# An adaLN transformer block on eight cores: second phase rebuilt around transposing and adding transfers

**Profile.** One profiled execution on the slowest core, in us unless ns is written; L12 is line 12 of the kernel. 1 busy time (PEld: TensorE's weight loads), 2 busy tenths in 40 slices (PEclk: granted clock), 3 DMA queues, 4 the chain that ended last, 5 costly groups with the idle time before them and its releaser, 6 DMA issues.

```text
span 534.2 us, 5901 instructions; the slowest of 8 cores (524.2 to 534.2 us)
## 1 busy us (share of the span) xinstructions
PE 403.4 (76%) x2048; PEld 188.0 (35%) x2048; DVE 290.9 (54%) x478; ACT 258.4 (48%) x362; POOL 155.2 (29%) x156
## 2 busy tenths in 40 slices
PE   0454678988899983889302979999899997999295
PEld 0211243444445441344101434444344443444042
DVE  4564746452294667653103746566466674655774
ACT  0822568774742321993302672456734667331431
POOL 2000505130074300000102234434344443444264
PEclk9986679889999996999755998999999999899699
DMA  7999999969957899000011021112211122112002
GB/s 232 338 336 296 330 341 331 329 236 306 333 182 268 254 266 362 33 1 2 0 40 39 1 79 42 77 40 79 80 42 78 39 80 79 41 78 80 0 39 118
DMA packets 15452, 79.13 MB, mean 148 GB/s; under 512 B 2368, under 2 KB 2368, under 8 KB 9280
## 3 DMA queue, kind: packets, MB, share of 16 engines
q1 hardware_dynamic: 13392, 71.94, 39.7%
q0 software_dynamic: 2032, 6.84, 4.4%
HBM read 70.36 MB, written 8.41 MB: 147 GB/s over the span
## 4 chain that ended last, share of the span: by engine, by line
PE 40%; DMA 27%; ACT 14%; DVE 9%; issue 6%; POOL 3%; SPq 1%; POOLq 0%; DVEq 0%; ACTq 0%
PE pb L901 14%; PE pb L959 11%; PE pb L938 9%; DMA stage<-wmod_b 8%; DMA wa<-wmod_a 5%; DVE junk L592 4%; DMA rows<-gbb_c 4%; DMA rows<-gws_c 3%; PE pb L877 2%; DMA stage<-ffn_w 2%; DMA silr<-c_row 2%; DMA stage<-wo 2%; DMA stage<-wu 2%; ACT rn L779 2%; PE pb L947 1%
## 5 line engine op out<-in xcount | busy, mean ns | idle before, releaser
L592 DVE SCALAR_TENSOR_TENSOR junk<-stage,silr 128x1024 f32<-128x1024 f32 x32 | 53.6, 1675 | 52.7 <-DMA stage<-wmod_b 52.1
L959 PE MATMUL pb<-fq,xqT 128*128 128x512 bf16 x256 | 63.6, 397 | 23.5 <-ACT xqT L815 12.8
L517 POOL TENSOR_TENSOR xr<-xr,h 128x512 f32<-128x512 f32 x30 | 49.1, 1641 | 54.2 <-DVE h L694 54.2
L901 PE MATMUL pb<-h,wq_s 128*128 128x512 bf16 x256 | 63.2, 392 | 0.0
L901 PE MATMUL pb<-h,wu_s 128*128 128x512 bf16 x256 | 60.8, 385 | 0.0
L877 PE MATMUL pb<-wv_s,h 128*128 128x512 bf16 x256 | 60.6, 391 | 0.0
L938 PE MATMUL pb<-wo_s,u_s 128*128 128x512 bf16 x256 | 57.7, 379 | 1.3 <-DVE u_s L632 1.3
L877 PE MATMUL pb<-wk_s,h 128*128 128x512 bf16 x208 | 50.0, 399 | 0.0
L809 ACT ACTIVATE xq<-h,cst,rs 128x1024 f16<-128x1024 f32 x16 | 19.8, 1237 | 56.9 <-DVE rs L688 56.9
L959 PEld LDWEIGHTS pb<-fq,xqT 128*128 128x128 bf16 x256 | 25.4, 101 | 56.3 <-issue 17.3
L627 DVE SCALAR_TENSOR_TENSOR q_s<-rn,pb 128x512 bf16<-128x512 f32 x32 | 21.9, 685 | 41.6 <-ACT rn L782 41.6
(11 more groups left out here) (92 smaller groups left out, 585.1 us busy)
## 6 DMA issues: line engine op xcount, KB each, us to landing
stage<-wmod_b SPq DMA_DIRECT2D x16, 1024.0 KB, 8.4
xr<-x_tm SPq DMA_DIRECT2D x24, 512.0 KB, 6.2
wa<-wmod_a SPq DMA_DIRECT2D x8, 1024.0 KB, 25.5
out_tm<-xr SPq DMA_DIRECT2D x16, 512.0 KB, 2.6
stage<-wk SPq DMA_DIRECT2D x4, 1024.0 KB, 22.4
stage<-wv SPq DMA_DIRECT2D x4, 1024.0 KB, 20.3
xr<-x_tm POOLq DMA_DIRECT2D x8, 512.0 KB, 11.9
stage<-wq SPq DMA_DIRECT2D x4, 1024.0 KB, 11.0
```

The lines of the kernel that those rows point to most:

```text
L517: pool.tensor_tensor(out=halves(x, hf), in0=halves(x, hf), in1=halves(h2[g % 4], hf), op=ALU.add).then_inc(s_sum, 1)
L592: t = dve.scalar_tensor_tensor(out=junk[:], in0=stage[n % SR][:, 1024 * d:1024 * d + 1024], scalar=1.0, in1=silr[:], op0=ALU.mult, op1=ALU ...
L901: t = pe.matmul(pb[BANK[s]][:], w[:, dc, 128 * ec:128 * ec + 128], h1[:, i, dc], start=(dc == 0), stop=(dc == NC - 1))
L959: t = pe.matmul(pb[BANK[s]][:], xqT[g % 2][:, ic], halves(fq[:, ic], hf), start=(ic == 0), stop=(ic == NC - 1))
```

**Timings so far.**

| | before |
|---|---|
| time, median of 3 runs | 536.15 us (534.19 to 536.16) |
| profiled execution: its time, its slowest core's span | 535.74 us, 534.2 us |
| spans of the cores | 524.2 to 534.2 us |
| TensorE matmuls busy | 403.4 us (76% of the span) |
| VectorE, ScalarE, GpSimd busy | 290.9, 258.4, 155.2 us |
| TensorE busy in 240 to 300 us | 28.25 of 60 us |
| TensorE busy in 300 to 500 us | 179.66 of 200 us |
| TensorE busy in 500 to 534 us | 20.95 of 34 us |

**Reference program.**

```python
mod = (silu(c) @ wmod).reshape(8, 6, 1, -1)           # c 8x1024, wmod 1024x6144
sa, ca, ga, sb, cb, gb = (mod[:, j] for j in range(6))
ga = (2 * (ga >= 0) - 1) * maximum(abs(ga), 0.25)     # gb the same
h = layernorm(x) * (1 + ca) + sa                       # x 8x2048x1024, float32
q, k = relu(h @ Wq.T) / 8, relu(h @ Wk.T) / 8          # 16 heads of 64
v, u = h @ Wv.T, silu(h @ Wu.T)
o = srms_norm(q @ (k.T @ v)) * u                       # per head, no softmax
x = x + ga * (o @ Wo.T)
h = layernorm(x) * (1 + cb) + sb
# FFN: h by token and weight by output channel rounded to -128..127, scales amax/127
x = x + gb * ((h_q @ w_q.T) * h_scale * w_scale + bias)
```

**Modification.** FFN weights and tokens are now turned by transposing transfers of the SP queue, in bfloat16 after a subtraction on VectorE; TensorE's turns and ScalarE's copies go. The FFN product of a group follows two groups behind its Wo product instead of one, and in a group units of 128 channels and half products alternate (unit, Wo half, unit, Wo half, unit, FFN half, unit, FFN half). Products of phase two share five PSUM banks instead of four. All output rows but the last group's are first filled with the bias row, and GpSimd's queue then adds x and later the FFN result to them in DRAM. The scale vectors go through DRAM on the SP queue, ahead of the fills and of the first token turn. Wo is scaled by VectorE, not GpSimd; all eight FFN weight roundings stand in phase two.

```diff
 NC = 8
 HALF = 1536.0
 UP = 1024.0
-RATE = 0.7
+RATE = 0.62
 XR = 5
 SR = 3
 
...
@@ -33,11 +33,9 @@
     mods.append(("row", 0))
     for c in range(4):
         mods += [("piece", 1, c), ("cast", "wu", c)]
-    mods.append(("row", 1))
     for c in range(4):
         mods += [("wo", c), ("piece", 2, c)]
-    mods += [("row", 2)] + [("piece", 3, c) for c in range(4)] + [("row", 3)]
-    mods += [("fround", ec) for ec in range(3)]
+    mods += [("row", 1)] + [("piece", 3, c) for c in range(4)] + [("row", 3)]
     out = [("xh", g) for g in range(4)] + [("tp", 0, c) for c in range(4)]
     for dc in range(NC):
         out += [("wa", dc), ("kc", dc)]
@@ -97,27 +95,28 @@
     for n in range(16):
         out += x_unit(0, n)
         if n % 2:
-            out.append(("fturn", n // 2))
-        ec = {0: 3, 1: 4, 3: 5, 5: 6, 7: 7}.get(n)
-        if ec is not None:
-            out.append(("fround", ec))
-    out.append(("scales",))
+            out.append(("fround", n // 2))
+        if n % 2 and n > 1:
+            out.append(("fturn", n // 2 - 1))
+    out += [("fturn", 7), ("scales",)]
     for g in range(12):
         i, j = divmod(g, 4)
         x = [x_unit(i + 1, n) for n in range(4 * j, 4 * j + 4)]
-        out += x[0] + [("w", g, 0), ("w", g, 1)]
+        out += x[0] + [("w", g, 0)]
         out += [("turn", g - 1)] if g else []
-        out += [("norm", g)] + x[1]
-        out += [("f", g - 1, 0)] if g else []
-        out += [("mod2", g)] + x[2]
-        out += [("f", g - 1, 1)] if g else []
-        out += [("quant", g)] + x[3]
-    for what, g in (("w", 12), ("turn", 11), ("norm", 12), ("f", 11), ("w", 13), ("mod2", 12), ("quant", 12),
-                    ("norm", 13), ("w", 14), ("mod2", 13), ("quant", 13), ("turn", 12), ("norm", 14), ("f", 12),
-                    ("mod2", 14), ("turn", 13), ("quant", 14), ("w", 15), ("norm", 15), ("f", 13), ("mod2", 15),
-                    ("turn", 14), ("quant", 15), ("f", 14), ("turn", 15), ("f", 15)):
+        out += x[1] + [("w", g, 1), ("norm", g)] + x[2]
+        out += [("f", g - 2, 0)] if g > 1 else []
+        out += [("mod2", g)] + x[3]
+        out += [("f", g - 2, 1)] if g > 1 else []
+        out += [("quant", g)]
+        out += [("addx", g - 1), ("again", g + 4)] if g else []
+    for what, g in (("w", 12), ("turn", 11), ("norm", 12), ("addx", 11), ("f", 10), ("mod2", 12), ("quant", 12), ("w", 13),
+                    ("norm", 13), ("addx", 12), ("turn", 12), ("f", 11), ("mod2", 13), ("quant", 13), ("w", 14), ("norm", 14),
+                    ("addx", 13), ("turn", 13), ("mod2", 14), ("quant", 14), ("w", 15), ("norm", 15), ("addx", 14),
+                    ("addx", 15), ("turn", 14), ("f", 12),
+                    ("mod2", 15), ("quant", 15), ("f", 13), ("turn", 15), ("f", 14), ("f", 15)):
         out += [(what, g, hf) for hf in range(2)] if what in "wf" else [(what, g)]
-    return out
+    return [s for s in out if s[0] != "again" or s[1] < NG]
 
 
...
-BANK = OPEN | {s: 4 + n % 3 for n, s in enumerate(RING_A)} | {s: (4, 5, 6, 3)[n % 4] for n, s in enumerate(RING_B)}
+BANK = OPEN | {s: 4 + n % 3 for n, s in enumerate(RING_A)} | {s: (4, 5, 6, 3, 7)[n % 5] for n, s in enumerate(RING_B)}
...
-            for g in range(NG):
-                key = NG + g
-                if g == NG - 1:
-                    sp.wait_ge(s_sumv, 2)
-                else:
-                    sp.wait_ge(s_sum, 2 * g + 2)
-                sp.dma_start(out=bass.AP(d_out, g * 128 * D, [[D, 128], [1, D]]), in_=xr[key % XR][:]
-                             ).then_inc(d_out_[key % XR], 16)
-                if g + XR < NG:
-                    sp.wait_ge(*out_landed(g))
-                    sp.dma_start(out=xr[key % XR][:], in_=bass.AP(d_x, (g + XR) * 128 * D, [[D, 128], [1, D]])
-                                 ).then_inc(d_xs[key % XR], 16)
-            for g in range(NG - XR, NG):
-                sp.wait_ge(*out_landed(g))
+            for s in B:
+                if s[0] == "fturn":
+                    ec = s[1]
+                    if ec == 0:
+                        sp.wait_ge(s_kp, 32)
+                    sp.wait_ge(s_fb, ec + 1)
+                    sp.dma_start_transpose(out=fq[:, :, 128 * ec:128 * ec + 128], in_=wib[ec % 4][:]
+                                           ).then_inc(d_fq[ec % 4], 16)
+                elif s[0] == "scales":
+
+                    sp.wait_ge(s_gbs, 2)
+                    for j in range(2):
+                        sp.dma_start(out=bass.AP(d_rows[2], j * D, [[1, 128], [128, NC]]), in_=gb2_c[:, j],
+                                     allow_slow_non_contiguous=True).then_inc(d_spill[2], 16)
+                    sp.wait_ge(d_spill[2], 32)
+                    sp.wait_ge(s_fold, NC)
+                    sp.wait_ge(s_acc, 32)
+                    sp.dma_start(out=rows2[:], in_=bass.AP(d_rows[2], 0, [[0, 128], [1, 2 * D]])).then_inc(d_row[2], 16)
+                    sp.wait_ge(d_row[2], 16)
+                    for j in range(4):
+                        for g in range(4 * j, min(4 * j + 4, NG - 1)):
+                            sp.dma_start(out=bass.AP(d_out, g * 128 * D, [[D, 128], [1, D]]), in_=row_gbb
+                                         ).then_inc(d_fill[j], 16)
+                elif s[0] == "turn":
+                    g = s[1]
+                    sp.wait_ge(s_xi, g + 1)
+                    if g >= 2:
+                        sp.wait_ge(s_fp, NTH["f", g - 2, 1])
+                    sp.dma_start_transpose(out=xqT[g % 2][:], in_=xqb[g % 2][:]).then_inc(d_xqT[g % 2], 16)
+                elif s[0] == "again":
+                    g = s[1]
+                    sp.wait_ge(*x_added(g - XR))
+                    sp.wait_ge(s_r2, NTH["norm", g - XR])
+                    sp.wait_ge(s_hc, g - XR + 1)
+                    sp.dma_start(out=xr[(NG + g) % XR][:], in_=bass.AP(d_x, g * 128 * D, [[D, 128], [1, D]])
+                                 ).then_inc(d_xs[(NG + g) % XR], 16)
+            x = xr[(2 * NG - 1) % XR]
+            for hf in range(2):
+                sp.wait_ge(s_sum, hf + 1)
+                sp.dma_start(out=bass.AP(d_out, (NG - 1) * 128 * D + 512 * hf, [[D, 128], [1, 512]]),
+                             in_=halves(x, hf)).then_inc(d_last, 16)
+            for g in range(NG - 5, NG - 1):
+                sp.wait_ge(*y_added(g))
+            sp.wait_ge(d_last, 32)
...
-                elif s[0] == "wo":
-                    c = s[1]
-                    n = STAGE[s]
-                    if c == 0:
-                        pool.wait_ge(d_row[0], 16)
-                        pool.wait_ge(s_wa, 2 * NC)
-                    pool.wait_ge(*st_landed(n))
-                    for d in range(2):
-                        pool.tensor_tensor(out=wo[:, 2 * c + d], in0=stage[n % SR][:, 1024 * d:1024 * d + 1024],
-                                           in1=row_g[:], op=ALU.mult).then_inc(s_fold, 1)
+                elif s[0] == "row" and s[1] == 0:
...
                 if s[0] == "scales":
-                    pool.wait_ge(s_gbs, 2)
-                    pool.wait_ge(s_fold, NC)
-                    pool.wait_ge(s_acc, 32)
-                    row_through(3, gws_c, row_g)
-                    row_through(4, gbb_c, row_gbb)
+                    continue
...
-                elif s[0] == "quant":
-                    g = s[1]
-                    x = xr[(NG + g) % XR]
-                    pool.wait_ge(s_hc, g + 1)
-                    if g == 0:
-                        pool.wait_ge(d_row[4], 16)
-                    pool.tensor_tensor(out=x[:], in0=x[:], in1=row_gbb[:], op=ALU.add).then_inc(s_xb, 1)
-                elif s[0] == "f" and s[1] < NG - 1:
-                    g, hf = s[1:]
-                    x = xr[(NG + g) % XR]
+                elif s[0] == "addx":
+                    g = s[1]
+                    if g % 4 == 0:
+                        pool.wait_ge(d_fill[g // 4], 16 * (4 if g < 12 else 3))
+                    if g < NG - 1:
+                        pool.wait_ge(s_x1, NTH["w", g, 1])
+                        pool.dma_start(out=bass.AP(d_out, g * 128 * D, [[D, 128], [1, D]]), in_=xr[(NG + g) % XR][:],
+                                       accum_op=ALU.add).then_inc(d_ax[(NG + g) % XR], 16)
+                    else:
+                        pool.wait_ge(s_hc, NG)
+                        pool.tensor_tensor(out=xr[(NG + g) % XR][:], in0=xr[(NG + g) % XR][:], in1=row_gbb, op=ALU.add
+                                           ).then_inc(s_xb, 1)
+                elif s[0] == "f" and s[2] == 1 and s[1] < NG - 1:
+                    g = s[1]
+                    pool.wait_ge(*x_added(g))
                     pool.wait_ge(s_y, NTH[s])
-                    if hf == 0:
-                        pool.wait_ge(s_xb, g + 1)
-                    pool.tensor_tensor(out=halves(x, hf), in0=halves(x, hf), in1=halves(h2[g % 4], hf),
-                                       op=ALU.add).then_inc(s_sum, 1)
```

(154 more changed lines are left out.)

37 lines of the change are left out of this document (14 added, 23 removed).

**Estimate beforehand.** TensorE was taken as the bound from 300 to 500 us, waits before and after. Terms of 8, 5, 15 and another 8 us made 36 us off, 8 us were given back: 508 us, range 488 to 531 us.

**Outcome.** New time over old: 0.942, so faster.

| | before | after |
|---|---|---|
| median time | 535.68 us | 505.05 us, ratio 0.942 [0.938, 0.947] |
| span of the profiled slowest core | 534.2 us | 504.6 us |
| TensorE matmuls busy | 403.4 us | 387.8 us (36 of 1,856 records missing) |
| ScalarE, GpSimd busy | 258.4, 155.2 us | 233.7, 76.3 us |
| first attention output begins | 209.03 us | 194.77 us |

The account below looks back on a forecast made before the run.

Parts of the forecast that it names:

- So the stall moves rather than goes; I count 5 us off: Scale vectors, group 0: its FFN product waits instead for the first token turn, 55 to 75 us behind them; 5 us off.
- The seam: Between the phases: three weight roundings now stand behind the first attention output instead of ahead of it; 8 us off.
- The groups: Turns' 9.8 us of matmuls leave TensorE, and its 12.8 us of waits for ScalarE's copies mostly go; 15 us off.
- another 8 us: Last four groups: the better order takes this off, less what the last adding transfer costs.
- The 8 us given back: Allowance added to the time for adding and transposing transfers, of which no row has a price.
- The other side: Slow transposing or adding transfers: 16 groups each wait 4 us for buffers, plus the stall; about 550 us; slower 0.10.

**Why the prediction came out right.**

**The main cause.** Two vectors' trips through DRAM no longer hold GpSimd. Before, GpSimd went through them one after the other, 16.0 and 18.9 us, the second norm of group 0 stood behind that in its list, and TensorE stood still for 30.1 us. In the kernel before with only these trips moved to SP's queue, both at once, the time fell from 543.6 to 514.3 us and that wait to 4.1 us; in the changed kernel with only the trips put back on GpSimd, it rose from 510.6 to 532.2 us. So 22 to 29 us hang on this one move, queue and overlap together. Everything else in the change is worth 4 to 11 us net, by which of the two comes first. These runs were on a chip where the trips were longer: 21.4 and 21.3 us in the kernel before with late roundings. Their 7.9 us more are just what the kernel before took more there (543.6 against 535.7 us), so on the chip of the prediction the move should be worth about 20 us; that is an estimate.

**Total, 508 us predicted, 505.05 us measured.** That the total came so close is luck: its terms were off on both sides and cancelled. By the profiled cores the seam of the two phases gave 14.3 us (8 predicted), the place of the vectors 17.9 us (5), the groups 16.7 us (15), and the last four groups lost 19.3 us (a gain of 8 predicted). 3.5 us of the second and of the last are only the FFN product of one group, which the new order puts off to the end.

**The step that failed most: "So the stall moves rather than goes; I count 5 us off".** It said that TensorE, no longer held by the vectors' trips, would wait nearly as long for the first turn behind them. The first half was right: the FFN product of group 0 began 57.8 us behind the vectors (from 231.4 to 289.2 us; the estimate was 55 to 75 us), after a wait of 20.4 us for a turn behind 15 fills, and with the fills moved behind the turns that wait went and 11.9 us came off. The size was wrong, by a factor of three by the trace (14.4 us without the product put off) and of four by the move undone (21.6 us). The trips overlap almost wholly, 20.4 us for both instead of 34.9 us in turn, where little overlap was assumed, and so the turn came at the near end of the estimate. By the step's own sum (52 us behind before, with 17 us less work done) 57.8 us behind gives 11 us off; how the rest parts stays open.

**The seam, 8 us predicted.** The first attention output came 14.3 us earlier, but the reason given, three weight roundings out of its way, carries little alone: with the roundings late and all else as before the kernel took 538.96 against 543.6 us, and that output came 6.0 us earlier. A wait of 10.8 us for the k.T v blocks went, and 5.7 us came back as TensorE waiting to turn the late weights. Without turns on TensorE that wait has no place; that the two changes need each other is argued from these traces, not run. A second reason was overlooked: beside GpSimd's scaling of Wo, VectorE's multiply-and-sum over a 128x1024 tile took a mean of 1675 ns; with the scaling on VectorE itself, 1224 ns, 14.4 us less over 32 of them, all of it in the four that ran beside GpSimd's Wo products. What that alone is worth stays open.

**The groups, 15 us predicted.** The size was right: from the Wo product of group 3 to that of group 12 it took 131.1 us instead of 147.8, 16.7 us less. The waits for ScalarE's copies went, and TensorE was busy for 119.25 of 120 us. What the turns off TensorE, the distance of two groups and the fifth bank are worth singly was not run.

**The tail, "another 8 us" off predicted.** Wrong side: from the Wo product of group 12 to the end 74.5 us instead of 55.2, 19.3 us more, with one product more to do. The step took the order as what sets the tail, and priced the adding transfer only as a last landing. With plain stores in place of the adding transfers, and nothing else changed, the kernel took 484.05 instead of 510.63 us, and its tail 50.5 instead of 74.6 us: adding costs 26.6 us, nearly all in the tail. There adding transfers and turns are in flight together, the turn of group 11 took 16.6 us instead of 4.4, and no units are left for TensorE to do meanwhile. The turns put ahead of the reloads brought 8.6 us, and the wait went to the next turn. Without the adding the order would have paid: 50.5 us is 4.7 us less than before. The 8 us given back for transfers that no row priced were the right thought, a third of the size.

**The other side, every group waiting 4 us, about 550 us.** It did not happen, and its sum does not come out: sixteen waits of 4 us on top of 508 us would be 572 us. From 296 to 420 us turns landed in 4.2 to 5.7 us and adding transfers in 5.7 to 9.4 us, and the two groups of distance covered both. It was near, though. In this stretch each turn stood behind a reload of x that waits until an adding transfer has landed, and so the two did not meet: for the 4.3 us of the turn issued at 412.48 us GpSimd's queue moved nothing. With the turns put ahead of the reloads they took 6.6 to 8.5 us in the same stretch.

**What to carry to other kernels.**

Look at what a busy queue's owner does next: an engine that waits for its own transfer holds everything behind it in its list, and moving two vectors of 1,024 numbers to an idle queue, both at once, was worth more than the rest of the rebuilt phase. A new mechanism is hidden only as long as other work stands beside it; price it in the tail, where nothing does. And a sum of terms that hits the total proves none of them: measure the largest one alone, and undo it alone.

**What the runs showed of the hardware.**

- Adding transfers choke turns that are in flight with them. From 420 us on the median turn took 4.0 us beside plain stores and 8.1 us beside adding ones, in single cases 16.6 and 26.1 us. While the turn of 16.6 us ran, the DMA engines showed a share of 0.98 to 1.31 and moved 88 to 98 GB/s (445 to 455 us). The Trainium skill (DMA: Bandwidth & Descriptors, Rules for kernel authors) says that a transpose next to ordinary DMAs needs nothing. That is said of keeping transfers apart so that the data stays right, and the page gives no time for the two side by side; beside plain stores the runs here show no price, beside adding transfers they do.
- The way of 1,024 elements of 4 bytes to DRAM took 16.0 to 21.6 us alone, and two at once 15.5 to 23.6 us, while the load of both as rows on all partitions, 1 MB, took 5.6 us in the changed kernel: their time is not that of bytes. The Trainium skill (same page and section) says that a strided last dimension becomes one descriptor per element, which fits.
- GpSimd held VectorE up. Before, VectorE's multiply-and-sum beside four of GpSimd's Wo products lasted until the last of them had ended (timeline):

```profile
147.84 10.64 DVE L592 SCALAR_TENSOR_TENSOR junk<-stage,silr 128x1024 f32<-128x1024 f32 x1 [7.75 <-DMA stage<-wmod_b]
148.13 9.26 POOL L481 TENSOR_TENSOR wo_s<-stage,row_g 128x1024 bf16<-128x1024 f32 x4
```

  Alone it takes 1.22 us; the other three that ran beside Wo products took 2.56, 3.35 and 2.82 us. The Trainium skill (SBUF — State Buffer, SBUF: two separate sides) says that the two engines share a pair of ports, and that whichever starts first holds it for its whole instruction. The trace agrees with the hold and not with the order: VectorE's record begins 0.29 us before GpSimd's first, and VectorE waited through four instructions, not one.
- A standstill also costs clock. After TensorE had stood for 15.9 us, the granted clock was 0.50 (1.2 GHz), and the FFN product that ended the wait took 5.55 us instead of 3.61.
